# Full 128-partition operands for the routing-weight matmuls and the gate-logit transposes of a GNN and mixture-of-experts kernel

### What does this kernel compute?

```python
x = x + relu(segment_sum(norm[:, None] * (layernorm(x) @ W.T + b)[row], col, n))  # 10000 x 512 nodes, 2500 edges + loops
h = layernorm(x)
gate_probs = softmax(h @ gate_w.T)                  # E = 16 experts
top_v, top_i = top_k(gate_probs, 4)
top_v = softmax(top_v)
combine = einsum('tk,tke->te', top_v, one_hot(top_i, E))
for e in range(E):                                  # width F = 32 each
    routed += combine[:, e:e+1] * (gelu(h @ re_w1[e] + re_b1[e]) @ re_w2[e] + re_b2[e])
shared = mean over j of (gelu(h @ se_w1[j] + se_b1[j]) @ se_w2[j] + se_b2[j])       # 2 shared experts
x = x + routed + shared
```

### What does the change do?

The spreading matmuls take all 128 rows of `expert_of` and `h_hi` instead of the first 48. Rows 16 to 31 and 48 to 63 of that block of `h_hi` were cleared at the start, rows 64 to 127 hold the shared experts' hidden values, and `expert_of` is zero in all of these. The logits' copy to SBUF takes all 128 rows of the PSUM bank, the transposes take 128 rows and the full 128x128 identity, and give 128 columns a tile instead of 16, of which VectorE's copy reads the first 16.

```diff
-        logits_f = sb("logits_f", [E, GN])
+        logits_f = sb("logits_f", [128, GN])
...
-                sc.activation(logits_f[0:E, :], ps[0:E, BANK[0], 0:GN], ACT.Copy).then_inc(act_done, 1)
+                sc.activation(logits_f[:, :], ps[:, BANK[0], 0:GN], ACT.Copy).then_inc(act_done, 1)
...
-                v.tensor_copy(lg[0:P, :, 0:E], ps[0:P, SMALL, 0:J * E].rearrange("p (j e) -> p j e", e=E)).then_inc(gated, 1)
+                v.tensor_copy(lg[0:P, :, 0:E], ps[0:P, SMALL, :].rearrange("p (j e) -> p j e", e=128)[:, :, 0:E]).then_inc(gated, 1)
...
-                    op = t.transpose(ps[0:P, SMALL, j * E:(j + 1) * E], logits_f[0:E, j * P:(j + 1) * P], ident[0:E, 0:E])
+                    op = t.transpose(ps[0:P, SMALL, j * 128:(j + 1) * 128], logits_f[:, j * P:(j + 1) * P], ident[:, :])
...
-                t.matmul(ps[:, SPREAD[m % 2], 0:GN], expert_of[0:CW, m, :], h_hi[0:CW, MC, :],
+                t.matmul(ps[:, SPREAD[m % 2], 0:GN], expert_of[:, m, :], h_hi[:, MC, :],
                          start=True, stop=True).then_inc(spread, 1)
```

### What does the profiler show before the change?

The page is one execution under the profiler, slowest core; times in us unless marked ns, Lnnn a source line. Parts: engine busy times, 40 slices in busy tenths (PEclk is TensorE's granted clock), DMA queues, the critical chain, the costliest instruction groups (busy, mean ns, idle before and its releaser), DMA issues.

```text
span 1031.0 us, 14242 instructions
## 1 busy us (share of the span) xinstructions
PE 962.2 (93%) x4512; PEld 769.5 (75%) x4512; DVE 672.2 (65%) x1530; ACT 418.1 (41%) x697; POOL 358.8 (35%) x705
## 2 busy tenths in 40 slices
PE   6549287999999999999999999999999999999998
PEld 6438275878787787877878778787877878778785
DVE  6867658675766758566675766757666685766543
ACT  3354235343443443534344443433534344433331
POOL 8887653315133150432415233151331405221010
PEclk9978689999999999999999999999999999999999
DMA  6754320022030211302113030211202113010111
GB/s 165 173 159 112 109 60 10 18 72 81 9 89 7 83 49 41 90 3 85 33 56 88 1 91 9 80 57 32 88 5 87 45 43 88 1 48 3 39 40 40
DMA packets 47266, 61.61 MB, mean 60 GB/s; under 512 B 34867, under 2 KB 34867, under 8 KB 42192
## 3 DMA queue, kind: packets, MB, share of 16 engines
q1 hardware_dynamic: 21432, 51.23, 17.0%
q0 software_dynamic: 25760, 9.42, 4.1%
HBM read 55.06 MB, written 25.60 MB: 78 GB/s over the span
## 4 chain that ended last, share of the span: by engine, by line
PE 84%; POOL 6%; DVE 3%; issue 3%; DMA 2%; ACT 1%; POOLq 0%; DVEq 0%
PE ps L1303 27%; PE ps L1330 22%; PE ps L1277 21%; PE ps L1321 4%; PE ps L1258 3%; PE ps L1246 3%; PE ps L1354 3%; PE ps L1283 1%; POOL sums L436 1%; DMA x_tile<-in_x,node_u 1%; POOL u_tile L494 1%; PE ps L1342 1%; DMA u_tile<-edge_sums,row_idx 1%; POOL x_tile L407 1%; DVE z_tile L930 1%
## 5 line engine op out<-in xcount | busy, mean ns | idle before, releaser
L468 POOL TENSOR_TENSOR sc<-st 125x4 f32<-125x4 f32 x40 | 10.6, 264 | 538.6 <-DVE st L956 451.5
L962 DVE TENSOR_TENSOR x_tile<-ps,x_tile 125x512 f32<-125x512 f32 x80 | 55.3, 691 | 140.0 <-PE ps L1330 140.0
L1330 PE MATMUL ps<-w_hi,h_hi 128*125 128x512 f32 x320 | 127.0, 397 | 0.0
L1330 PE MATMUL ps<-w_lo,h_hi 128*125 128x512 f32 x320 | 126.5, 395 | 0.0
L1330 PE MATMUL ps<-w_hi,h_lo 128*125 128x512 f32 x320 | 126.5, 395 | 0.0
L494 POOL DMA_INDIRECT u_tile<-edge_sums,row_idx x80 | 103.2, 1290 | 35.5 <-issue 35.5
L1303 PE MATMUL ps<-xT_hi,w_hi 128*128 128x500 f32 x400 | 113.2, 397 | 1.6 <-DVE xT_lo L943 1.4
L1303 PE MATMUL ps<-xT_hi,w_lo 128*128 128x500 f32 x400 | 107.8, 391 | 0.0
L1303 PE MATMUL ps<-xT_lo,w_hi 128*128 128x500 f32 x400 | 106.7, 388 | 0.0
L649 ACT ACTIVATE h_hi<-hid 128x500 fp32r<-128x500 f32 x80 | 48.3, 624 | 132.0 <-DVE hid L968 132.0
L631 ACT ACTIVATE zT_hi<-ps 128x500 fp32r<-128x500 f32 x80 | 46.6, 583 | 126.6 <-PE ps L1246 126.6
(11 more groups left out here) (204 smaller groups left out, 1816.8 us busy)
## 6 DMA issues: line engine op xcount, KB each, us to landing
x_tile<-in_x SPq DMA_DIRECT2D x20, 896.0 KB
out<-x_tile SPq DMA_DIRECT2D x19, 896.0 KB
edge_sums<-sums SPq DMA_DIRECT2D x4, 672.0 KB
x_tile<-in_x SPq DMA_DIRECT2D x20, 104.0 KB
out<-x_tile SPq DMA_DIRECT2D x19, 104.0 KB
edge_sums<-sums SPq DMA_DIRECT2D x4, 448.0 KB
u_tile<-edge_sums,row_idx POOLq DMA_INDIRECT x80, 3.6
dst_bc<-in_dst SPq DMA_DIRECT2D x1, 1220.7 KB
```

Of the source, the lines that this page charges most:

```text
L962: v.tensor_tensor(x_j, ps[0:P, BANK[9 + j], :], x_j, ALU.add).then_inc(out_ready, 1)
L1330: op = t.matmul(ps[0:P, BANK[9 + j], :], lhs[:, m, j * P:(j + 1) * P], rhs[:, m, :], start=False, stop=m == MC - 1 and n == 2)
```

### What were the times without the change?

| | |
|---|---|
| median of 3 runs | 1033.75 us (1032.44 to 1033.95) |
| profiled execution, span | 1031.0 us |
| mean granted TensorE clock | 0.973 of full |
| TensorE matmuls busy | 962.2 us (93%) |
| weight loads busy | 769.5 us (75%) |
| VectorE busy | 672.2 us (65%) |
| ScalarE busy | 418.1 us (41%) |
| GpSimd busy | 358.8 us (35%) |
| chain that ended last | PE 84%, POOL 6%, DVE 3%, issue 3%, DMA 2%, ACT 1% |

### What was predicted before the run?

The prediction took TensorE to bound the kernel: 0.80 + 0.31 = 1.11 us a group, 22 us in 20 groups, taken as 20 us, leaving 1013.8 us, 8 times in 10 between 1010 and 1019 us.

### What happened to the run time?

Run time went down by 1.9%.

The changed kernel takes 1014.27 us (1013.48 to 1016.15, four runs) against 1033.26 us beside it, 19.0 us less: ratio 0.9813, 95% interval 0.9801 to 0.9825.

A forecast was written before the change was run, and what follows sets the result against it.

The forecast's parts named there:

- What bounds the kernel: Steady group: the chain of waits runs through TensorE alone, so a shorter TensorE stretch should shorten the group by as much.
- Where the time sat: Spreading matmuls and logit transposes, with the matmuls behind them: they cost more than their columns, together 1.11 us a group.
- The reason given: At the small operations: a weight load for fewer rows doesn't run ahead under the matmul before, standing 0.35 us idle first.
- The terms of the sum: Savings per group at both changed places: 0.80 + 0.31 = 1.11 us, 22 us in 20 groups.
- The logit site: Four logit transposes and the 35 matmuls behind them: together 0.31 us a group to be saved.
- The spreading site: Two 48-row matmuls and the gate matmuls behind: 0.40 us to be saved a visit, 0.80 us a group.
- The deduction of 2 us for the first and last group: In these groups other engines are waited for and the clock is lower, so 20 us was taken instead of 22.
- The way to the other side: Pauses belong to waits ahead, which stay; only 80 wider logit transposes count, some 14 ns dearer each: estimated 1035 us.

### Why was the prediction right, and where its terms were off?

**The main cause.** TensorE operations that take 64 or fewer rows, between operations of more, cost time at the change to them and at the change back: 0.37 us for the two changes around a pair of spreading matmuls, 0.30 us for those around the four logit transposes. The changed kernel has no such change left. The number that shows it: with both sites at 64 rows (and the transposes 64 columns wide) the kernel takes 1034.66 us, as the kernel before (ratio 1.0005), and with 65 instead of 64, all else the same, 1011.88 us. How the price divides between the change down and the change back is not shown apart, as every run has them in pairs; equal halves would be about 0.18 us each.

**What bounds the kernel: right.** TensorE was taken to be the only engine in the chain of a steady group, so that what it saves is saved whole. The group's period fell from 43.95 to 42.98 us; 20 times 0.97 us is 19.4 us, and 19.0 us were measured.

**Where the time sat: right.** It was read as pauses around the small operations, not as their streaming. Starts 0.32 to 0.34 us apart became 0.22 to 0.24 us apart, though each spreading matmul streams the same 500 columns from more rows.

**The reason given: right in kind, too narrow.** The prediction took it that a weight load of fewer rows doesn't run ahead under the matmul before. But of two 48-row loads in a row the second did run ahead, by 0.23 us. It is over a change of height that no load ran ahead, in either direction: when only the second of two spreading matmuls had 48 rows, its load stood idle 0.36 us and that of the full-height matmul behind it 0.24 us, and the visit stayed as dear as with two of 48 rows (0.98 us between the gate matmuls around it, 0.69 us with full height). The price thus goes by changes and not by the number of small matmuls. The idle time of the load path is not the price: it was 0.36 us, while at each change the first matmul starts about 0.10 us late and the next one about 0.10 us late again, against the starts of the changed kernel. The Trainium skill, "TensorEngine Tiling (Array Packing)", Key Properties, states that changing the tiling mode drains TensorE, and its section Tiling Modes lists heights of 128, 64 and 32 rows. The step between 64 and 65 rows agrees with these heights, and the loads that wait at a change with the drain; no trace here shows the array itself run empty.

**The terms of the sum: one too large.** The logit site was priced at 0.31 us a group and came to 0.32 us (a group takes 43.30 us with the spreading matmuls alone changed, 42.98 us with both). The spreading site was priced at 0.80 us a group and brought 0.65 us (43.95 to 43.30 us). This is the term that was mis-sized, by 0.15 us. 0.09 us of it lies in the visits: the gate matmuls behind a full-height pair take 2.81 and 2.79 us, not the 2.76 us of those behind transposes that served as the yardstick, and the pair 0.46 us for 0.45; from the start of the first pair to that of the third gate run a group went from 8.08 to 7.37 us, 0.71 us less. Another 0.06 us came back between the start of the third gate run and the next logit transposes (24.02 us before, 24.08 us with the spreading matmuls alone at 128 rows), mainly in twelve second-layer matmuls. Why those take longer stays open; with 65 rows that stretch was 24.01 us again.

**The deduction of 2 us for the first and last group: borne out by no run.** All 20 groups at 0.97 us are 19.4 us, and 19.0 us were measured; from the second last logit turn to the last it went from 42.38 to 41.44 us, 0.94 us less, about as in the others. The deduction happened to cancel most of what the sum had too much (20 groups at 0.14 us are 2.8 us). That 1013.8 us lay so near the 1014.27 us measured is luck to that extent.

**The way to the other side: didn't occur.** It was that the pauses belong to the waits ahead of the operations, and that only the wider transposes count. The waits are still in the program and the pauses are gone. The wider transposes cost less than the narrow ones in place: four take 0.44 us in the chain against 0.53 us, although the recorded duration of one rose from 255 to 272 ns. ScalarE's copy of the logits over 128 partitions went from 577 to 587 ns, off the chain.

### What carries over to other kernels?

Where TensorE sets the time, look at each operation that uses 64 or fewer rows between ones of more: starts further apart than those of its neighbours, and a weight load that sat idle for "issue", betray a change of height. If the missing rows can be made harmless by zeros on one side, taking them along cost no streaming time here (starts 0.23 us apart, as for the full-height neighbours) and saved 0.37 us a visit. It must be counted per visit and not per matmul: making only half of the small matmuls of a visit full brought nothing in that visit (0.98 us between the gate matmuls around it either way), and 65 rows did as much as 128. A sum of pauses read piece by piece promised 1.11 us a group here, and the group gave 0.97 us: such a sum is best checked against the time from one group to the next.

### What did the runs show that was not expected?

- The step is sharp, and flat on both sides: a pair of spreading matmuls and the gate run behind it take 0.65 + 2.96 us at 48 and at 64 rows, 0.46 + 2.79 us at 65 and 0.46 + 2.81 us at 128.
- 65 rows seem a little faster than 128: 1011.88 against 1014.27 us, but the intervals of the ratios overlap (0.9772 to 0.9805, 0.9801 to 0.9825). Part is seen: a group takes 42.94 us (208.34 to 251.28 us, from one logit turn to the next) against 42.98 us, 0.8 us in 20 groups. Another part is in the profiled execution with 128 rows: three groups are longer than the rest, by 2.6 us together, and none is with 65 rows. In the longest TensorE waited 1.55 us for VectorE's second residual. The execution with 65 rows doesn't have this wait, the one with only the spreading matmuls at 128 rows does:

```profile
592.79 1.14 PE L1303 MATMUL ps<-xT_hi,w_hi 128*128 128x500 f32 x4 [1.55 <-DVE x_tile L962]
```

  Whether this wait comes with the change or by chance was not tried.
